# Two spreads in one bank, and other places for the late work of a two-layer graph kernel

### What is the reference?

```python
x1  = layernorm(x + max_over_neighbours(x, adj))        # 0 where a row has no neighbour
h   = x1 @ W
e   = leaky_relu((h @ a_src)[:, None] + (h @ a_dst)[None, :], 0.2)
valid = (adj > 0) & (h.sum(axis=1) != 0)[None, :]
att = softmax(where(valid, e, -1e9), axis=1) on valid, else 0
att = where(att >= 1e-4, att, 0) * valid.sum(axis=1)[:, None]   # and 0 where the row's top is not over 1e-4
out = layernorm(x1 + elu(h + att @ h))
```

### Which lines change?

- `spread_s(0)` makes two products, groups 0 and 1, into the two halves of one fill behind u = 10, and `spread_rho(0)` and `spread_rho(1)` follow each other on ScalarE at u = 11. The fill behind u = 12 is gone, so the two banks of `psS` change places for all later small products.
- VectorE, group 7: `limit` moves ahead of `direct_max` and `decode` at u = 6, `take_shift` ahead of `make_lists` at u = 8. The copy of `ws_rep` moves from group 7 to group 1. `normalise(5)` and `join(7)` move behind the last piece of step 0's mask.
- TensorE, second loop: `route` of group 6 one step later; `route`, `index`, `turns` and `heads` of group 7 one step later; `find_range` from step 19 to 21; `spread_s(4)` from step 20 to 19, where it waits for the heads of group 7 and no longer for the range.
- VectorE, second loop: `extra_rows(7)` one step later, `scale_part(5)` and `ranges` from step 19 to 21, `take_ranges` from 22 to 23. `ENDS[0]` is 22, so the sums of group 0 stand one step sooner, with what follows from it (`finish(0)` and `place_suspects(0)` ahead of `take_sums(1)`; the loads of x1 and the store of group 0 on SP; ScalarE's exponential and logarithm of group 0).
- ScalarE: a relu of one column at the very start; `spread_rho(4)` one step sooner.

```diff
-ENDS = [23, 26, 29, 32, 35, 38, 43, 49]
+ENDS = [22, 26, 29, 32, 35, 38, 43, 49]
...
-EARLY = [("shift", 7, 0), ("spread", 10, 0), ("spread", 12, 1)]
+EARLY = [("shift", 7, 0), ("spread", 10, 0)]
+
+SPREAD_IN = {0: 0, 1: 0, 2: 2, 3: 3}
...
+            act.wait_ge(consts_dve, 1)
+            nc.scalar.activation(std[:, 0:1], ones[:, 0:1], ACT.Relu)
             split(0, 0)
...
                 if g < BEGUN:
-                    b = wait_fill(act, ("spread", g, 0))
-                    from_ps, done = regions(("spread", g, 0))[0], free[b]
+                    fill = ("spread", SPREAD_IN[g], 0)
+                    b = wait_fill(act, fill)
+                    from_ps, done = regions(fill)[g - SPREAD_IN[g]], free[b]
...
-                nc.scalar.activation(rho[g % 4], from_ps, ACT.Exp, bias=cols[:, 3:4], scale=1.0 - ALPHA).then_inc(done, 1)
+                spread = nc.scalar.activation(rho[g % 4], from_ps, ACT.Exp, bias=cols[:, 3:4], scale=1.0 - ALPHA)
+                if g:
+                    spread.then_inc(done, 1)
...
-                            wait_taken(act, "spread", g)
+                            wait_taken(act, "spread", SPREAD_IN[g])
...
                         spread_rho(0)
-                    if g == GROUPS - 1 and u == 13:
                         spread_rho(1)
...
-                    if g >= BEGUN and i == AT[g, 0] - (1 if g == BEGUN else 3):
+                    if g >= BEGUN and i == AT[g, 0] - (2 if g == BEGUN else 3):
                         spread_rho(g)
...
             def spread_s(g):
 
+                if g == 0:
+                    b = claim(("spread", g, 0))
+                    pe.wait_ge(w_aug_ready, 1)
+                    for k in range(2):
+                        mm = nc.tensor.matmul(regions(("spread", g, 0))[k], ws_rep[:, :], x1T[:, k * ROWS:(k + 1) * ROWS],
+                                              start=True, stop=True)
+                    mm.then_inc(filled[b], 1)
+                    return
...
                     if g == BEGUN:
-                        wait_taken(pe, "range", 0)
+                        wait_taken(pe, "heads", GROUPS + 2)
...
                     if g == GROUPS - 1 and u == 10:
                         spread_s(0)
-                    if g == GROUPS - 1 and u == 12:
-                        spread_s(1)
...
-                if i == 4:
+                if i == 5:
                     late("route", GROUPS)
...
-                if i == 13:
+                if i == 14:
                     late("route", GROUPS + 1)
-                if i == 14:
+                if i == 15:
                     late("index", GROUPS + 1)
-                if i == 16:
+                if i == 17:
                     late("turns", GROUPS + 2)
-                if i == 17:
+                if i == 18:
                     heads(GROUPS - 1)
                 if i == 19:
+                    spread_s(BEGUN)
+                if i == 21:
                     find_range()
-                if i == 20:
-                    spread_s(BEGUN)
...
+                        if g == GROUPS - 1 and u == 6:
+                            wait_taken(dve, "heads", GROUPS - 1)
+                            limit(DCOL, slice(0, SHIFT_SEGS))
...
+                        if g == GROUPS - 1 and u == 8:
+                            take_shift()
                         if u in (8, 9):
                             make_lists(g - 1, u - 8)
...
-                        if u == 15 and g >= 2:
+                        if u == 15 and 2 <= g < GROUPS - 1:
                             normalise(g - 2)
...
+                    if g == 1 and u == 14:
+                        V.tensor_copy(ws_rep[:, :], w_aug[:, SCOL:SCOL + 1].to_broadcast([P, P])).then_inc(w_aug_ready, 1)
...
-                join(g)
+                if g < GROUPS - 1:
+                    join(g)
             mask_piece(0, 2)
+            normalise(GROUPS - 3)
+            join(GROUPS - 1)
...
                 if i == 14:
                     scale_part(4)
+                if i == 15:
                     extra_rows(GROUPS - 1)
...
-                if i == 19:
+                if i == 21:
                     scale_part(5)
                     ranges()
-                if i == 22:
+                if i == 23:
                     take_ranges()
                     row_columns()
```

More of the change, by code:

```diff
@@ L1164, in spread_s @@
             def spread_s(g):
+                if g == 0:
[6 more added lines that the diff above has]
+                    return
                 if g < BEGUN:
                     b = claim(("spread", g, 0))
-                    if g == 0:
-                        pe.wait_ge(w_aug_ready, 1)
                     to_ps, done = regions(("spread", g, 0))[0], filled[b]
@@ L1747, in _ @@
                             mask_piece(0, u - 14)
-                        if u == 15 and g >= 2:
+                        if u == 15 and 2 <= g < GROUPS - 1:
                             normalise(g - 2)
[L1750 to L1753, removed]
-                            wait_taken(dve, "heads", GROUPS - 1)
-                            limit(DCOL, slice(0, SHIFT_SEGS))
-                        if u == 8:
-                            take_shift()
-                        if u in (12, 13):
-                            scale_part(u - 12)
-                join(g)
+                    if g == 1 and u == 14:
+                        V.tensor_copy(ws_rep[:, :], w_aug[:, SCOL:SCOL + 1].to_broadcast([P, P])).then_inc(w_aug_ready, 1)
+                    if g == GROUPS - 1 and u in (12, 13):
+                        scale_part(u - 12)
+                if g < GROUPS - 1:
+                    join(g)
             mask_piece(0, 2)
+            normalise(GROUPS - 3)
+            join(GROUPS - 1)
             def take_sums(g):
```

### Where does the old version spend its time?

The page is one execution under the profiler, slowest core; times in us unless marked ns, Lnnn a source line. Parts: engine busy times, 40 slices in busy tenths (PEclk is TensorE's granted clock), DMA queues, the critical chain, the costliest instruction groups (busy, mean ns, idle before and its releaser), DMA issues.

```text
span 740.0 us, 17485 instructions
## 1 busy us (share of the span) xinstructions
PE 656.4 (89%) x6605; PEld 505.7 (68%) x6675; DVE 581.1 (79%) x1320; ACT 579.0 (78%) x853; POOL 365.7 (49%) x534
## 2 busy tenths in 40 slices
PE   2999999999999999999977799997979797999661
PEld 1556666666665666666644798997979797999651
DVE  5566758888879888898876999858469999989672
ACT  4898888788787787887858797983669999898171
POOL 4200088888887888878868839990000000000030
PEclk9999999999999999999999899998999999899957
DMA  9996737785976959769714323311321323240030
GB/s 174 212 225 124 162 80 138 169 201 111 210 166 136 213 108 197 155 128 209 170 50 129 95 73 109 114 36 44 92 66 51 105 75 94 73 134 2 15 61 17
DMA packets 60513, 87.38 MB, mean 118 GB/s; under 512 B 7714, under 2 KB 33326, under 8 KB 60428
## 3 DMA queue, kind: packets, MB, share of 16 engines
q0 software_dynamic: 27328, 42.14, 32.1%
q1 hardware_dynamic: 33100, 44.10, 19.0%
HBM read 108.12 MB, written 21.04 MB: 175 GB/s over the span
## 4 chain that ended last, share of the span: by engine, by line
PE 47%; DVE 25%; ACT 12%; POOL 8%; issue 6%; DMA 0%; POOLq 0%; DVEq 0%; ACTq 0%
PE psS L1057 15%; DVE acc L1458 6%; PE psA L1028 5%; POOL G L704 5%; PE psR L1038 5%; PE psR L1247 4%; PE psA L1247 3%; PE psC L1247 3%; DVE x_split L1705 3%; ACT x_split L874 2%; ACT adj_in L874 2%; PE psC L1072 2%; PE psC L1076 2%; ACT at_home L786 2%; POOL G L712 2%
## 5 line engine op out<-in xcount | busy, mean ns | idle before, releaser
L704 POOL DMA_INDIRECT G<-in_x_dram,idx x160 | 183.2, 1145 | 58.4 <-DVE idx L1548 28.4
L1057 PE MATMUL psS<-hot,x_split 128*128 128x512 bf16 x698 | 196.2, 385 | 7.6 <-DVE shift L1659 2.5
L1458 DVE TENSOR_TENSOR acc<-acc,psS 128x1024 f32<-128x1024 f32 x120 | 146.0, 1217 | 69.5 <-PE psS L1057 66.6
L786 ACT ACTIVATE at_home<-psA 128x1024 fp8e4<-128x1024 bf16 x128 | 133.0, 1039 | 53.4 <-PE psA L1028 52.5
L793 ACT ACTIVATE hot<-psR,is_none 128x512 bf16<-128x512 f32 x256 | 166.0, 701 | 6.1 <-PE psR L1038 4.8
L1057 PEld LDWEIGHTS psS<-hot,x_split 128*128 128x128 bf16 x768 | 73.7, 98 | 67.6 <-DVE acc L1458 3.4
L739 POOL DMA_INDIRECT adj_in<-in_adj_dram,exact_idx x4 | 5.1, 1284 | 204.1 <-DVE exact_idx L1992 203.2
L1072 PEld LDWEIGHTS psC<-taken_book,hot 128*128 128x128 bf16 x1024 | 61.0, 97 | 60.7 <-issue 8.9
L1038 PE MATMUL psR<-at_home,first 128*128 128x512 fp8e4 x256 | 98.2, 384 | 3.4 <-ACT hot L793 3.3
L712 POOL DMA_INDIRECT G<-in_x_dram,idx_extra x80 | 90.6, 1132 | 15.1 <-POOL G L696 10.9
L1028 PE MATMUL psA<-ident_bf,adj_in 128*128 128x128 bf16 x1024 | 79.4, 221 | 14.0 <-DVE taken_book L1433 10.4
(11 more groups left out here) (316 smaller groups left out, 1209.6 us busy)
## 6 DMA issues: line engine op xcount, KB each, us to landing
adj_in<-in_adj_dram POOLq DMA_DIRECT2D x28, 1024.0 KB
adjT_dram<-at_home SPq DMA_DIRECT2D x32, 512.0 KB, 3.9
at_home<-adjT_dram SPq DMA_DIRECT2D x32, 384.0 KB, 3.6
adj_in<-in_adj_dram POOLq DMA_DIRECT2D x8, 512.0 KB, 8.3
at_home<-adjT_dram SPq DMA_DIRECT2D x16, 256.0 KB, 2.9
G<-in_x_dram,idx POOLq DMA_INDIRECT x160
own<-in_x_dram SPq DMA_DIRECT2D x8, 256.0 KB
x_dram<-x1w SPq DMA_DIRECT2D x8, 256.0 KB, 3.3
```

What stands on the lines that cost most here:

```text
L704: pool.indirect_dma_start(out=G[:, SLOT_AT[n], :], out_offset=None, in_=x, in_offset=bass.IndirectOffsetOnAxis(ap=idx[:, t, k:k + 1], axis=0),
L786: nc.scalar.copy(at[:, 2 * u:2 * u + 2, :], turn_home, saturate=True).then_inc(at_ready, 1)
L1057: mm = nc.tensor.matmul(psS[:, b, s % 2 * ROWS:(s % 2 + 1) * ROWS], x_split[:, k, s, :], hot[:, n % 4, :], start=(k == 0), stop=(k == 2))
L1458: V.tensor_tensor(acc_flat, acc_flat, psS[:, b, :], ALU.max).then_inc(free[b], 1)
```

### How fast was the old version?

| | |
|---|---|
| median of 3 runs | 741.63 us (741.19 to 742.03) |
| profiled execution | 741.82 us, of it span of the core 740.0 us |
| mean granted clock of TensorE | 0.959 of full speed |
| busy: PE, DVE, ACT, POOL | 89%, 79%, 78%, 49% of the span |
| first loop | to about 407 us |
| second loop | 412 to 694 us |

### What was expected?

No engine was taken to bound the whole; the chain was followed as leads. First half 6.5 plus second half 4.9 gave 11.4 us off the 741.63 median: 730.2 us, range 727 to 737.5.

### What happened to the run time?

The edit saved 0.64% of the run time.

The changed kernel takes 735.92 us (median of 6 runs, 734.61 to 737.12) against 741.25 (also 6 runs, 738.83 to 742.03), so 5.3 us faster by the medians. The ratio of the means is 0.9936, 95% interval 0.9916 to 0.9956, which is 3.3 to 6.2 us. The forecast was 11.4 us faster and 730.2; the range of 727 to 737.5 held the time. The sign was right, the size twice too large. The profiled execution took 735.69, its span is 733.9 at a mean clock of 0.960.

The account below looks back on a forecast made before the run.

Parts of the forecast that it names:

- First half: Last group's loop, up to weigh step 4 and group 7's list: a lead of 6.5 us from shift and one fill.
- the shift: Group 7, shift reduced ahead of group 6's lists: lead 3.0 us (1.9 of wait, 1.1 of clock), bounds 1.4 and 3.9.
- the earlier limit: Group 7, limit moved sooner: saves nothing by itself, as TensorE then waits for the bank that VectorE's maximum frees.
- The one fill: Last group, one fill for two spreads, both table loads gone: 2.4 us of wait and 1.1 of clock.
- normalise and join: Moved behind step 0's last mask piece: step 0 gains 1.8 us, which ends in step 4's mask wait; zero.
- the first relu: ScalarE's small relu at the start: removes no table load and runs while ScalarE waits for x; zero.
- Second half: Late work one step later in the second loop, up to step 28's relus: worth 4.9 us, bounds 0 and 7.
- Route 9: TensorE behind step 14: finds extra_max after 0.5 us instead of 4.80, and 4.4 us at clock 0.50 vanish.
- The new wait ahead of step 20: TensorE idle from 521.0 to 527.9, 6.9 us, until scale_part(5); step 20 then takes 5.5 at the low clock.
- rival 1: Only the first half counts: low clock behind the new wait lasts some 14 us; time 735.1, chance 0.13.
- rival 2: Only the second half counts: group 7's gathers take 6 longer or its list gains little, route 9 waits; 736.7, chance 0.13.
- Rival 3: Slower: TensorE stays at 1.2 GHz after the 6.9 us wait, from step 20 on; 743.3 at 30 us; chance 0.05 with unnamed losses.

Follow-up runs that it names:

- rows_at_14: The changed kernel with the wait for group 7's extra rows and their maxima back ahead of step 15's mask: ratio 0.9961.
- combo: The changed kernel with the edits of scale_early and pieces16, plus a small exponential on ScalarE that loads its table while waiting for the heads: 729.39 us, ratio 0.9858.
- rows_half: The changed kernel with 5 of the 10 extra gathers of group 7 left out, and VectorE's wait for them to match: ratio 0.9863.
- shift_late: The changed kernel with the shift back behind the lists of group 6 and the copy of ws_rep back in group 7: ratio 0.9954.
- pieces16: The changed kernel with the masks of steps 14 and 15 in three instructions of 1.2 us each instead of one of 3.35: ratio 0.9908.
- combo_sums0_late: combo with ENDS[0] at 23, so group 0's sums stand behind step 23: ratio 0.9862.
- scale_early: The changed kernel with scale_part(5) and the ranges back ahead of the mask of step 20: ratio 0.9912.

### Why was the prediction right and wrong?

**First half: right, 1.2 us too much.** Forecast lead 6.5 at the last group's list, measured 5.3. The miss is in the shift: lead 2.1 at VectorE's next maximum (380.26 against 382.36), not 3.0. The rows of before:

```profile
372.70 0.46 PE L1154 MATMUL psS<-spread,ones 128*128 128x128 f32 x2 [2.27 <-DVE spread L1654]
...
382.36 1.22 DVE L1458 TENSOR_TENSOR acc<-acc,psS 128x1024 f32<-128x1024 f32 x1 [3.09 <-PE psS L1057]
```

and of the change:

```profile
373.70 0.82 PE L1064 MATMUL psS<-hot,x_split 128*128 128x512 bf16 x3 [1.99 <-DVE acc L1469]
...
380.26 1.22 DVE L1469 TENSOR_TENSOR acc<-acc,psS 128x1024 f32<-128x1024 f32 x1 [0.17 <-PE psS L1064]
```

The prediction let the earlier limit cost nothing, because TensorE "then waits for the bank that VectorE's maximum frees". It does, 1.99 at 373.70, and that wait was followed by 374 to 378 at clock 0.60. The low clock of the earlier trace rows did not vanish, it moved ahead of the shift. This part is luck: before waited 2.27 at 372.70 and stayed at 1.00 until 378, and in rows_at_14 and combo, with the same wait of 2.0, 374 to 378 is at 1.00. Counted from the maximum at 361.6 in before, these two kernels lead by 3.0 at the next maximum, as forecast, and the change by 2.2; by the list they lead by 5.8 and 6.2, the change by 5.4. TensorE's waits of the change from 370 to 412 us, the three longest:

```profile
PE psR L1258 <- DVE adj_in L1716: 3.7, 1, 3.7
PE psS L1064 <- DVE acc L1469: 2.0, 1, 2.0
PE psR L1045 <- ACT hot L795: 1.1, 1, 1.1
```

The first is weigh step 0 (5.33 before), the last stood at 3.29 and was forecast at 0.9. The one fill was sized at 3.5; in the change's trace the lead grew by 3.3 there, and undoing it cost 3.9 at the list. The table load ahead of the eviction is back when the second fill is back (395.27). By the Trainium skill (ScalarE: Activation LUTs, section Table sets), which has copy in every set, this load ahead of a copy would not be there. That the measured 5.3 is near the 5.2 that the prediction worked out by this rule is chance, as both loads went. Zero for normalise and join and for the first relu: nothing in the traces speaks against it, and the relu was tried alone.

**Second half: wrong, in one step.** The step that failed is an overlap put at nothing: step 15's mask was to run "meanwhile", beside the gathers. The failing words are: "Route 9 there finds extra_max after 0.5 instead of 4.80, and the 4.4 us at 0.50 vanish. VectorE meanwhile has step 15's mask done ahead of its wait for the rows." The second sentence undoes the first. The mask, run ahead of that wait, runs during the gathers, and a gather that GpSimd issues under a mask is held until the mask ends. That cost 2.5 us (3.49 instead of 1.00), and with 1.1 missing from the first half (the extra gathers start 5.4 sooner than before, not 6.5) the rows came at 498.84, not 495.3. Route 9 waited 3.27 and started at 501.03, 3.7 later than the 497.3 of the sum, and TensorE fell to the lower clock: route 2.01 instead of 1.02, step 15's first rows 1.07 instead of 0.61. From there on everything is late by nearly one amount: y 5.1 (509.64 for 504.5), step 20 at 5.4 (533.26 for 527.9), then 0.9 more, as step 20 ran 6.42 at 0.50 where 5.5 was allowed, and the relus of step 28 6.5 (569.20 for 562.7). That is the missing 6.5 of 11.4. rows_half puts the rows in time (read at 491.01), and 11.3 of the forecast's 11.4 us are there at step 28 (574.12 to 562.87).

**The rest held.** The new wait ahead of step 20 was forecast at 6.9 and is 7.16, ended by scale_part; spread_s(4) runs ahead of it; from 569 to 649 us VectorE is busy for 76.4 of 80 us and ScalarE for 77.6, and the lead stays.

**Rivals.** The time is rival 1's (735.1) by rival 2's mechanism: route 9 waits again, while rival 1's low clock of 14 us did not come. The prediction gave rival 2 a chance of 0.13, as singles that "vary"; that they vary with VectorE's instructions stood in the same trace of before, where the gather under step 14's mask ends 0.87 us after it:

```profile
489.56 3.35 DVE L1705 SCALAR_TENSOR_TENSOR x_split<-x_split,at_home 128x3072 f32<-128x3072 f32 x1
489.76 4.02 POOL L712 DMA_INDIRECT G<-in_x_dram,idx_extra  x1 [0.17 <-POOL G L696]
```

Rival 3 did not come: behind both waits the clock is back within 6 us, and the longest stretch at the lower level in any trace here is about 20 us (700 to 720 in before, behind the last sums). No run shows the 50 us that the Trainium skill (TensorE: Matmul & The Clock Gate, section Seeing it yourself) warns of.

### What carries over to other kernels?

When an instruction is moved from behind a wait to ahead of it, ask what the awaited engine does in that time and whether the two can run side by side; "done meanwhile" is a cost until a row shows the overlap. A wait that goes makes a new wait the limit: two waits traded for two others gave nothing, while an edit to each of the two that were left, with a table load run during a wait (combo), took 7.5 us from the stretch behind the list, of which a luckier clock may be a part. And compare by a stretch between two milestones, with the clock of that stretch beside it, since executions of one kernel spread over 3 to 6 us (shift_late 733.65 to 739.73).

### What did the runs show of the hardware?

- GpSimd's gathers are held by VectorE. Of the change's 246 indirect transfers, 213 take under 1.3 us; each of the other 33 ends 0.81 to 0.88 us after the end of a single VectorE instruction with two inputs in SBUF. The longest, 7.11 at 465.40, ends 0.88 after six mask pieces in a row. It matters where VectorE reads: 49 gathers start 0.05 us or more behind the start of such an instruction, with more than 0.2 us of it left, and none of them takes under 1.08 us; 67 start so under an instruction with one of two inputs in PSUM, as `acc<-acc,psS`, and none of them takes over 1.09. The Trainium skill, SBUF — State Buffer, section Who interferes with whom, says that a VectorE instruction with two inputs in SBUF contends with a GpSimd instruction that reads SBUF, and that issue order decides which of the two is blocked. The traces agree for gathers that come second, and pieces16 shows that the unit of the hold is often the single instruction: 1.88 under pieces of 1.2, 4.02 under one of 3.35. What makes a hold last over several pieces, no run here shows.
- The length of a wait alone does not tell whether the lower clock follows. The same wait of 2.0 us for VectorE's maximum was followed by 0.60 over 374 to 378 in the change and by 1.00 in rows_at_14 and combo. Behind the wait for the extra rows, 2.2 us in combo_sums0_late were followed by 0.66 over 499 to 504, 2.5 in combo by 1.00 over 500 to 505; 3.3 in the change by 0.72 over 501 to 507, and 3.5 in scale_early by 0.50.
